# GNN, linear attention and mixture of experts on one core: the routing tail in five parts, and each expert tile's first weights loaded for the tile

**Profiler page.** How to read it: one execution, slowest core, us unless ns; L and a number is a source line. 1 busy time by engine, 2 the same in 40 slices (tenths; PEclk the granted TensorE clock), 3 DMA queues, 4 the chain that set the end, 5 groups by cost and what they waited for, 6 DMA issues and landing times.

```text
span 1378.5 us, 24985 instructions
## 1 busy us (share of the span) xinstructions
PE 1246.6 (90%) x7388; PEld 961.7 (70%) x7389; DVE 740.3 (54%) x2024; ACT 595.7 (43%) x1551; POOL 566.7 (41%) x538
## 2 busy tenths in 40 slices
PE   8999998799899999999999838792999999999996
PEld 6544444466666677777776517791999999999995
DVE  6831221477878798888887777501333333333331
ACT  2323332356665666666665625400433333333331
POOL 0000004777777777777777100364222222222222
PEclk9999999889999999999998965555999999999998
DMA  6333444445545545545444338322122222222221
GB/s 237 157 126 139 154 192 149 126 131 144 138 138 138 138 136 140 136 133 143 133 134 134 122 154 335 110 90 76 31 35 35 38 38 35 36 37 38 35 36 22
DMA packets 69728, 155.06 MB, mean 112 GB/s; under 512 B 14845, under 2 KB 41845, under 8 KB 64143
## 3 DMA queue, kind: packets, MB, share of 16 engines
q0 software_dynamic: 30816, 70.11, 21.8%
q1 hardware_dynamic: 38832, 83.92, 17.2%
HBM read 108.03 MB, written 45.95 MB: 112 GB/s over the span
## 4 chain that ended last, share of the span: by engine, by line
PE 61%; DVE 10%; POOL 3%; issue 3%; ACT 1%; DMA 1%; DVEq 0%; ACTq 0%; POOLq 0%; SPq 0%
PE psum L1442 59%; DVE arena L871 2%; POOL expert_rows L571 2%; POOL expert_rows L576 2%; DVE arena L882 1%; PE psum L1671 1%; PE psum L1711 1%; DVE arena L861 1%; DMA expert_rows<-arena 1%; ACT arena L1332 1%; DVE arena L1022 1%; DVE arena L1018 1%; PE psum L1662 0%; DVE arena L864 0%; DVE arena L827 0%
## 5 line engine op out<-in xcount | busy, mean ns | idle before, releaser
L1442 PE MATMUL psum<-arena 128*128 128x128 f32 (+9 forms) x6827 | 1186.7, 320 | 53.2 <-DVE arena L882 30.9
L1442 PEld LDWEIGHTS psum<-arena 128*128 128x128 f32 (+4 forms) x6827 | 900.1, 180 | 304.2 <-issue 188.2
L561 POOL DMA_INDIRECT arena<-node_rows,idx_i x416 | 412.2, 991 | 138.3 <-issue 122.5
L585 POOL DMA_INDIRECT out<-arena x56 | 96.2, 1717 | 324.5 <-DVE arena L1244 286.1
L1425 ACT ACTIVATE arena<-psum,arena 128x128 f32<-128x128 f32 x448 | 126.2, 371 | 197.9 <-PE psum L1442 197.7
L871 DVE TENSOR_TENSOR arena<-arena 128x256 f32<-128x256 f32 x416 | 148.3, 418 | 2.0 <-ACT arena L1395 2.0
L1332 ACT COPY arena<-psum 128x792 f32 x104 | 85.1, 818 | 144.1 <-PE psum L1442 144.0
L1241 DVE TENSOR_TENSOR arena<-psum,arena 128x256 f32<-128x256 f32 x56 | 23.8, 425 | 222.7 <-PE psum L1442 222.7
L1326 ACT ACTIVATE arena<-iota_r,ndl 128x128 f32<-128x128 f32 x416 | 132.3, 394 | 0.8 <-issue 0.8
L1291 ACT COPY arena<-psum 128x512 f32<-128x512 f32 x100 | 58.3, 587 | 115.7 <-PE psum L1442 115.6
L1233 DVE TENSOR_SCALAR arena<-arena 128x1024 f32 x112 | 79.6, 753 | 42.0 <-PE psum L1442 25.7
(11 more groups left out here) (238 smaller groups left out, 702.2 us busy)
## 6 DMA issues: line engine op xcount, KB each, us to landing
node_rows<-arena SPq DMA_DIRECT2D x24, 1056.0 KB, 3.9
arena<-in_w SPq DMA_DIRECT2D x16, 1024.0 KB, 8.9
arena<-local_destinations SPq DMA_DIRECT2D x52, 256.0 KB
arena<-expert_rows SPq DMA_DIRECT2D x56, 130.0 KB, 2.0
arena<-node_rows,idx_i POOLq DMA_INDIRECT x416
arena<-item_runs SPq DMA_DIRECT2D x26, 128.0 KB
out<-arena SPq DMA_DIRECT2D x1, 3072.0 KB
arena<-in_x SPq DMA_DIRECT2D x4, 640.0 KB, 15.3
```

Of the source, the lines that this page charges most:

```text
L561: g.indirect_dma_start(out=ring[:, place(n, k), :], out_offset=None, in_=h_tab, in_offset=bass.IndirectOffsetOnAxis(ap=idx_i[:, i:i + 1], ...
L585: g.indirect_dma_start(out=out, out_offset=bass.IndirectOffsetOnAxis(ap=tok_u[:, par:par + 1], axis=0), in_=y_out[:, par], in_offset=None, ...
L1442: return t_.matmul(o, lhsT, rhs, start=first, stop=last, **kw)
```

**Starting point.**

| | before |
|---|---|
| time, median of 3 | 1381.98 us (1381.38 to 1383.66) |
| profiled execution | 1380.42 us |
| its span | 1378.5 us |
| mean granted TensorE clock | 0.919 |
| TensorE busy (matmul) | 1246.6 us, 90% |
| TensorE weight load busy | 961.7 us, 70% |
| VectorE busy | 740.3 us, 54% |
| ScalarE busy | 595.7 us, 43% |
| GpSimd busy | 566.7 us, 41% |
| HBM read, written | 108.03 MB, 45.95 MB |

**Task.**

```python
xn = _layernorm(x)
x = x + gnn(xn, ...) + mix(xn, ...)            # 50,000 edges, 8 types; linear attention
# mixture of experts, on layernorm(x), which it normalizes once more for the experts
def _L0_ffn_ref(x, Wr, br, ln_g, ln_b, W1, b1, W2, b2):
    logits = xt @ Wr + br                      # 256 x 8
    probs = softmax(logits)
    top_p, top_idx = top_k(probs, 2)
    weights = top_p / top_p.sum(axis=-1, keepdims=True)
    xn = (xt - mean(xt)) * rsqrt(var(xt) + 1e-5)
    xe = xn[None] * ln_g[:, None, :] + ln_b[:, None, :]
    h = gelu(einsum('end,edh->enh', xe, W1) + b1[:, None, :])     # W1: 8 x 256 x 1024
    y = einsum('enh,ehd->end', h, W2) + b2[:, None, :]            # W2: 8 x 1024 x 256
    out = (weights[:, :, None] * y_of_the_two_chosen).sum(axis=1)
x = x + ffn(layernorm(x), ...)
```

**Change tried.** The tail is cut into five parts of five tiles (CH). VectorE combines and normalizes part c + 1 before it chooses and routes part c; the ranks are carried from part to part; GpSimd scatters the rows of a part, both choices, as soon as it is routed. A row now carries all 8 gate values (XW grows from 260 to 268 elements), so nothing is rewritten between the choices. The normalized rows and the doubly normalized rows are both made by ScalarE from x, with two scales; the softmax is replaced by one exponential of the second's difference to the first.

W1 is no longer kept in SBUF. SyncE loads the 1 MB of a tile's expert from HBM for each of the 56 tiles, behind the tile's rows, into one of four buffers. The gain and the bias of the norm are applied when the transposed rows are copied out of PSUM (two operations of 128 by 128 in place of one of 128 by 256), so VectorE's scaling of W1 and TensorE's product of W1 with the norm's bias are gone.

```diff
-XW = D + 4
+XW = D + X + 4
+CH = 5
...
-            def load_w1(e):
-                sp.dma_start(w1_sb[:, e], w1[e].rearrange("p (c f) -> p c f", c=KC)).then_inc(w1_loaded, 16)
-
...
-            sp.wait_ge(q_made, NT)
-            for e in range(3):
-                load_w1(e)
...
             sp.wait_ge(x1_ready, 1)
-            for e in range(3, X):
-                load_w1(e)
             sp.dma_start(out[0:(NT - 1) * P, :].rearrange("(j p) d -> p j d", p=P), x_sb[:, 0:NT - 1, :]).then_inc(out_init, 16)
             sp.dma_start(out[(NT - 1) * P:N, :], x_sb[0:LASTN, NT - 1, :]).then_inc(out_init, 16)
...
+                experts = load_values(ENG.SP, ftab[0:1, bass.ds(4 * turn, 4)], X - 1)
                 sp.wait_ge(sent, 16 * 2 * NT)
                 sp.wait_ge(out_init, 16 * (4 + X))
                 for n in range(4):
                     sp.wait_ge(tile_done, 4 * turn + n + 1)
                     sp.dma_start(xg[:, n], x_rows[bass.ds(r_regs[n], P), :]).then_inc(xg_in[n], 16)
+                    sp.dma_start(w1_now[:, n].rearrange("p c f -> p (c f)"),
+                                 w1[bass.ds(experts[n], 1)].rearrange("e p f -> p (e f)")).then_inc(w1_in[n], 16)
...
-            s1_u, s2_u = slot_u
-            pool.wait_ge(send_ready, 1)
-            pool.wait_ge(xs_normed, NT)
-            for j in range(NT):
-                n = P if j < NT - 1 else LASTN
-                g.indirect_dma_start(out=x_rows, out_offset=bass.IndirectOffsetOnAxis(ap=s1_u[0:n, j:j + 1], axis=0),
-                                     in_=xs[0:n, j, :], in_offset=None).then_inc(sent, 16)
-            pool.wait_ge(send_ready, 2)
-            for j in range(NT):
-                n = P if j < NT - 1 else LASTN
-                g.indirect_dma_start(out=x_rows, out_offset=bass.IndirectOffsetOnAxis(ap=s2_u[0:n, j:j + 1], axis=0),
-                                     in_=xs[0:n, j, :], in_offset=None).then_inc(sent, 16)
+            for c in range(NT // CH):
+                pool.wait_ge(routed, c + 1)
+                for j in range(CH * c, CH * c + CH):
+                    pool.wait_ge(rows_normed, j + 1)
+                    n = P if j < NT - 1 else LASTN
+                    for w in range(2):
+                        g.indirect_dma_start(out=x_rows, out_offset=bass.IndirectOffsetOnAxis(ap=slot_u[0:n, w, j:j + 1], axis=0),
+                                             in_=xs[0:n, j, :], in_offset=None).then_inc(sent, 16)
...
+            def combine(c):
+                some = slice(c * CH * H, (c + 1) * CH * H)
+                iv = inv[:, some]
+                step(v.tensor_scalar(iv, cells[:, some, DH], 1e-12, None, ALU.add))
+                step.settle()
+                step(v.reciprocal(iv, iv))
+                step.settle()
+                part = cells[:, some, 0:DH]
+                step(v.tensor_tensor(part, part, iv.unsqueeze(2).broadcast_to([P, CH * H, DH]), ALU.mult))
+                step.settle()
+                to = x_sb[:, c * CH:(c + 1) * CH, :].rearrange("p j (h d) -> p (j h) d", h=H)
+                step(v.tensor_tensor(to, to, part, ALU.add))
+                step.settle()
+                if c == NT // CH - 1:
+                    dve.sem_inc(x1_ready, 1)
...
+            def spreads(c):
+
+                some = slice(c * CH, (c + 1) * CH)
+                for j in range(c * CH, (c + 1) * CH):
+                    step(v.bn_stats(stats_z[:, j, :], x_sb[:, j, :]))
+                step.settle()
...
+            def choose(c):
+                some = slice(c * CH, (c + 1) * CH)
+                lg = pr[:, some]
+                dve.wait_ge(logits_made, CH * (c + 1))
+                step(v.tensor_tensor(lg, psum[:, BANK[c], 0:CH * X].rearrange("p (t x) -> p t x", x=X), x_row(br_sb), ALU.add))
+                step.settle()
...
+                v.tensor_reduce(runner[:, some], lg, AX, ALU.max).then_inc(second_found, 1)
+                dve.wait_ge(second_found, c + 1)
...
+            def route(c):
+                some = slice(c * CH, (c + 1) * CH)
+                dve.wait_ge(second_raised, c + 1)
...
+                dve.wait_ge(ranked, c + 1)
+                step(v.tensor_tensor(rank, psum[:, 7, 0:CH * X].rearrange("p (t x) -> p t x", x=X), x_row(offset), ALU.add))
+                step.settle()
+                step(v.tensor_tensor(marked, top[:, c], rank.unsqueeze(1).broadcast_to([P, 2, CH, X]), ALU.mult))
+                step.settle()
+                step(v.tensor_reduce(slot_f, marked, AX, ALU.add))
+                step.settle()
+                step(v.tensor_copy(slot_u[:, :, some], slot_f))
+                step.settle()
...
+            combine(0)
+            spreads(0)
...
+            scales(0)
...
+            for c in range(NT // CH):
+                if c + 1 < NT // CH:
+                    combine(c + 1)
+                    spreads(c + 1)
+                choose(c)
+                if c + 1 < NT // CH:
+                    scales(c + 1)
+                route(c)
...
-            dve.wait_ge(sent, 16 * NT)
-            step(v.tensor_copy(xs[:, :, D], w2c))
-            step.settle()
-            dve.sem_inc(send_ready, 1)
...
 
-            def copy_xT(i, par):
+            def copy_xT(i, par, e_reg):
                 dve.wait_ge(xgT_made, i + 1)
-                v.tensor_copy(xgT[:, par], psum[:, 0, 0:D].rearrange("p (a n) -> p a n", a=KC)).then_inc(xgT_copied, 1)
-
-            def scale_w1(i, par, e_reg):
-                if not isinstance(i, int) or i > 1:
-                    dve.wait_ge(f1_made, 2 * i - 2)
-                for c in range(KC):
-                    last = v.tensor_scalar(w1_now[:, par, c], w1_sb[:, bass.ds(e_reg, 1), c, :].rearrange("p a f -> p (a f)"),
-                                           ln_cols[:, 0, bass.ds(e_reg, 1), c], None, ALU.mult)
-                last.then_inc(w1_scaled, 1)
+                for a in range(KC):
+                    last = v.tensor_scalar(xgT[:, par, a], psum[:, 0, a * P:(a + 1) * P], ln_cols[:, 0, bass.ds(e_reg, 1), a],
+                                           ln_cols[:, 1, bass.ds(e_reg, 1), a], ALU.mult, ALU.add)
+                last.then_inc(xgT_copied, 1)
...
+            def normed(c):
+                act.wait_ge(scales_ready, c + 1)
+                for j in range(c * CH, (c + 1) * CH):
+                    if j >= 2:
+                        act.wait_ge(yT_made, j - 1)
+                    x_tile(c, j, 0, y_ring[:, j % 2]).then_inc(y_made, 1)
+                    if j > c * CH:
+                        copy_yT(j - 1)
+                copy_yT((c + 1) * CH - 1)
+
+            def rows_of(c):
+                for j in range(c * CH, (c + 1) * CH):
+                    x_tile(c, j, 1, xs[:, j, 0:D]).then_inc(rows_normed, 1)
+
+            def raise_second(c):
+                some = slice(c * CH, (c + 1) * CH)
+                act.wait_ge(second_found, c + 1)
+                a_.activation(e2[:, some], runner[:, some], ACT.Exp).then_inc(second_raised, 1)
+
+            roots_of(0)
+            for c in range(NT // CH):
+                normed(c)
+                if c + 1 < NT // CH:
+                    roots_of(c + 1)
+                rows_of(c)
+                raise_second(c)
...
-            pe.wait_ge(w1_loaded, 16 * X)
-            pe.wait_ge(ln_loaded, 32)
-            for e in range(X):
-                for f in range(FC):
-                    for c in range(KC):
-                        last = mm(psum[:, 0, e * FC + f:e * FC + f + 1], w1_sb[:, e, c, f * P:(f + 1) * P], ln_cols[:, 1, e, c:c + 1], c == 0, c == KC - 1)
-                last.then_inc(w1_used, 1)
...
+            def ranks(c):
+                par = c % 2
+                pe.wait_ge(counted, c + 1)
+                before_ = passed[:, par].rearrange("p x t -> p t x")
+                mm(psum[:, 7, 0:CH * X], upper, seen[:, par, :, 1:].rearrange("p x t -> p t x"), True, False)
+                last = mm(psum[:, 7, 0:CH * X], ones[:], before_[:, 0:CH], False, True)
+                if c == NT // CH - 1:
...
+            for c in range(NT // CH):
+                turn_y(c * CH)
+                for j in range(c * CH, (c + 1) * CH):
+                    if j + 1 < (c + 1) * CH:
+                        turn_y(j + 1)
+                    logits(j)
+                ranks(c)
...
-                pe.wait_ge(w1_scaled, i + 1)
+            def hidden(i, slot, turn):
+                par = slot % 2
+                pe.wait_ge(w1_in[slot], 16 * (turn + 1))
                 pe.wait_ge(xgT_copied, i + 1)
                 for n in range(2):
                     for k in range(FC // 2):
                         f = n * FC // 2 + k
                         for c in range(KC):
                             last = mm(psum[:, 1 + 2 * par + n, k * P:(k + 1) * P],
-                                      w1_now[:, par, c, f * P:(f + 1) * P],
+                                      w1_now[:, slot, c, f * P:(f + 1) * P],
```

(209 more changed lines are left out.)

180 lines of the change are left out of this document (31 added, 149 removed).

**Forecast.** The prediction took the serial tail (807.2 to 959.3 us) as what changes, bounded by GpSimd's 64 us of scatters, with the PE-bound loop staying. Hidden matmuls starting at 920 instead of 959.3 take 39 us off: 1342 us, range 1326 to 1360.

**Effect.** Faster: a run takes 3.6% less time than it did.

The changed kernel takes 1332.36 us (median of 4 runs, 1329.94 to 1334.63) where the kernel before takes 1381.92 us. The ratio is 0.9639, with a 95% interval of 0.9619 to 0.9659: 3.6% faster, or 49.6 us. The profiled execution of the changed kernel is its slowest one, 1334.63 us, with a span of 1332.9 us.

A forecast was written before the change was run, and what follows sets the result against it.

The forecast's parts named there:

- The path: In the tail, GpSimd's 50 scatters are what stays on the path, at 1.28 us each, 64 us.
- The first scatter: In the tail, scattering can start once one part of five is routed: an estimated 26 us, at 833 us.
- The pace of the parts: In the tail, VectorE takes 15 us a part, including waits for ScalarE, against GpSimd's 12.8; scatters end at 907 us.
- The landing: At the tail's end, the last scatters end at 907 us and land at 913; a landing was counted as 6.0 us.
- The first weights: Before the expert loop, 1 MB of weights must load first: 7 us, so hidden matmuls start at 920 us, not 959.3.
- The expert loop: After the tail, 48 matmuls in 7.03 us a tile stay; 1 MB weight loads should hide, buffers freeing four tiles ahead.
- The way to the other side: In the expert loop, weight loads delay rows; PE waits 1 us a tile, 56 us, giving about 1399 us; slower 0.06.

**Why the prediction was right, and which terms were off.**

**The main cause.** The kernel became 49.6 us faster (1381.9 to 1332.4) because routing and scattering now run beside each other, and because TensorE's long product of W1 with the norm's bias, which would then have become the path, is gone. Both are needed, as four more kernels show, run beside 1382.3 us for the kernel before. With all 25 tiles routed in one part and W1 still loaded per tile, the kernel took 1379.9 us, 2.4 less than before. With the five parts and W1 kept in SBUF it took 1360.2 us, 22.1 less. With W1 loaded per tile and the old tail it took 1384.4 us, 2.2 more. The two halves by themselves add to -19.9 us, together they give -49.6. With the five parts, W1 kept and the product left out it took 1340.2 us; the last 7.8 us to the change are taken up under the landing. The prediction had 1342 us, about 40 us less than before, from the same path: GpSimd's scatters started early.

**The path.** The prediction took GpSimd's 50 scatters as what stays on the path, at 1.28 us each, 64 us. The size was right: they took 66.0 us without a pause for lack of work, from 833.05 to 899.07 us. As to the path, it was right to within 0.8 us: a second chain ends that much later. It runs through the routing of all five parts on VectorE and ScalarE, to 884.3 us, and then through small stores on SyncE's queue (see the landing).

**The first scatter.** It was put at 833 us, by adding up combine, statistics, root, logits, choice and route of one part of five tiles. It came at 833.05. Part of that agreement is chance: this execution began its tail 4.3 us later than the one of before that the estimate counted from, so the first part was estimated at 26 us where it took 21.6 (811.48 to 833.05).

**The pace of the parts (mis-sized).** The prediction gave VectorE 15 us a part, with a wait for ScalarE in each, a little over GpSimd's 12.8, so that the last scatter would end at 907. VectorE took 13.1 us a part, and its wait for ScalarE's exponential was 0.5 us in each of the first four. GpSimd was never out of work, and the last scatter ended at 899.07, 8 us before the forecast. The stretch from the tail's first step to the first hidden matmul (the first one with W1 in the expert loop) was forecast at 112.8 us (807.2 to 920) and took 102.6: 8 us of the difference are this pace (74 us from the first scatter to the end of the last forecast, 66.0 measured) and 4.2 us the first part (25.8 and 21.6), against which landing and weights took 2.0 us more than forecast.

**The landing (near in size, another cause).** The prediction counted 6 us from the last scatter's end to its landing. The 6.03 us of the kernel before that it went by run from the scatter's start (948.89 to 954.92); from its end it was 4.5. In the changed kernel 7.6 us pass from the end of the last scatter, 899.07, to the landing that opens the expert loop, 906.68, and the chain of waits ends there in a store of pad rows on SyncE's queue, issued at 896.97 and landed 9.7 us later. (Eight such stores write empty rows behind the last row of each expert; their addresses come out of the last part's routing, at 884.3 us.) They were issued behind the store of x and half of W2, which the combine of the last part releases, and 1 MB of the bias that goes with W2: from 866 to 899 us the DMA engines were busy all the time. The windows show it (the last two columns are the DMA share and GB/s, the one ahead of them TensorE's granted clock):

```profile
866.00:899.00 33.00, 9.76 (x42) 8.66 (x42) 16.36 (x77) 11.05 (x24) 25.36 (x26) 0.50 1.02 365
899.00:907.00 8.00, 0.00 (x0) 0.00 (x0) 0.00 (x0) 0.00 (x0) 0.08 (x1) 0.50 0.47 102
907.00:914.00 7.00, 1.27 (x5) 0.91 (x6) 0.73 (x2) 0.00 (x0) 0.00 (x0) 0.50 0.84 303
914.00:918.00 4.00, 4.00 (x27) 4.00 (x26) 0.73 (x2) 0.48 (x1) 0.00 (x0) 0.68 1.03 415
```

The pads are last by little. GpSimd still issued a scatter every 1.27 us in this crowded stretch, but the scatters took longer to land. The DMA view gives their count and their median time from start to landing, here for 833 to 865 us (DMA share 0.30), for 867 to 898 us (1.02), for the last scatter of the changed kernel, and for the last one of the kernel with five parts, W1 kept and the product left out:

```profile
expert_rows<-arena POOLq DMA_INDIRECT x24, 2.5
...
expert_rows<-arena POOLq DMA_INDIRECT x25, 7.6
...
expert_rows<-arena POOLq DMA_INDIRECT x1, 8.4
...
expert_rows<-arena POOLq DMA_INDIRECT x1, 15.8
```

So the last scatter of the changed kernel landed at 905.9 us (897.52 + 8.4), 0.8 us ahead of the pads: had the pads been in by then, the loop would have opened 0.8 us earlier and no more. Where more stood on the queue both came later. In the kernel with the product left out, whose five late loads of W1 come first, the last scatter landed 101.8 us and the last pad store 107.1 us after the tail's first reciprocal, where it is 94.4 and 95.2 in the changed kernel; it took 1340.2 us where the change takes 1332.4. The Trainium skill, in "DMA: Bandwidth & Descriptors", section "Queues, rings and completion order", says that each DMA engine takes turns between the queues it has work for, a packet at a time, and that within one ring it takes descriptors in order. The trace fits both: the scatters on GpSimd's queue kept landing, in 7.6 us at the median, while about 8 MB of SyncE's queue were under way, and the pads, issued behind these 8 MB, landed after them.

**The first weights (right in size).** The prediction took 7 us from the landing to the first hidden matmul, since 1 MB must now come first. It was 7.4 us (906.68 to 914.07), where it had been 4.3 (954.92 to 959.25). What ended last there was not the weights but the rows of the second tile, which stand behind them on the same queue and which TensorE transposes before the first tile's hidden matmuls. The weights landed at about 913.0 (907.52 + 5.5), these rows at 913.3:

```profile
913.38 0.69 PE L1707 MATMUL psum<-eye,arena 128*128 128x128 f32 x2 [3.62 <-DMA arena<-expert_rows]
```

With W1 per tile alone, the old tail kept, this term is seen by itself: 3.3 us on the path, 2.2 us in the median.

**The expert loop.** It was forecast to stay as it is, its loads hidden by the four buffers. That was right: 418.8 us from the first hidden matmul to the end, before 419.3, with 48 matmuls in 7.03 us per tile in both. The way to the other side, weight loads that hold up the rows and cost 1 us a tile, came about once, for the second tile (3.62 us, above), and not after it: inside the loop the trace shows no wait of TensorE for rows or weights. The DMA share in the loop went from 0.22 to 0.62, and that costs nothing here. The same stretch, before and after:

```profile
1050.00:1150.00 100.00, 100.00 (x695) 93.82 (x694) 36.38 (x84) 34.52 (x113) 23.91 (x14) 1.00 0.22 36
...
1050.00:1150.00 100.00, 100.00 (x692) 93.68 (x691) 21.45 (x69) 36.70 (x116) 21.59 (x14) 1.00 0.62 183
```

**What the prediction passed over.** It didn't name the product of W1 with the norm's bias, 256 matmuls that filled 54.6 us (875.3 to 929.9) of the kernel before:

```profile
875.33 54.61 PE L1442 MATMUL psum<-arena 128*128 128x1 f32 x256
```

Off the path there, it didn't change the sum, since the change removes it. In the kernel's order it stands behind the last ranks, and parts hardly move it: it starts 68.1 us after the tail's first reciprocal in the kernel before and 71.3 us after it with five parts and W1 kept. What moves is the end of the scatters, which no longer covers it: with W1 kept, TensorE's timeline has the product from 878.59 to 933.36, 19 us after SyncE had opened the expert loop at 914.22. Leaving it out of that kernel took 20.0 us off (1360.2 to 1340.2). A reader who had judged the two halves one at a time from the profile of before would have given the second half no worth, and it is worth 27.8 us (1360.2 to 1332.4) once the first is in. That W1 must come from HBM for this was not shown: a kernel that keeps W1 and makes the product elsewhere was not run.

**What to carry to other kernels.**

Where an engine must issue a long row of transfers after another has computed their addresses, cut the computation into parts whose cost is about that of issuing one part's transfers: the first part is then the only one that is seen. Here only five parts and one were run. Before that is counted as a gain, list what the other engines do in the shadow of the stretch that shrinks, and when it can start at the earliest: work that costs nothing there may be the next path, as a 54.6 us product was here. Look also at what stands on the DMA queues when the last transfers of the row are issued. Here 8 MB made the last scatter land in 8.4 us in place of 6.0 and put the small stores that the next stage waits for 0.8 us behind it; with 13 MB it was 15.8 us and 5.3 us. Putting the 4 MB of W2 behind the small stores was not tried.

**What the runs showed of the hardware.**

The product with the bias runs at the lower clock to its end, although TensorE has no idle moment in it. The windows of the kernel before show this stretch, then the idle one, then the first expert matmuls (busy us of TensorE, of its weight load, VectorE, ScalarE and GpSimd, each with its count; granted clock, DMA share, GB/s):

```profile
875.00:930.00 55.00, 55.00 (x259) 54.99 (x258) 10.63 (x40) 3.13 (x7) 33.38 (x35) 0.50 0.30 103
930.00:957.00 27.00, 0.56 (x2) 0.37 (x2) 1.89 (x4) 0.00 (x0) 15.89 (x16) 0.50 0.26 87
957.00:961.00 4.00, 3.06 (x14) 2.73 (x15) 2.08 (x4) 0.00 (x0) 0.00 (x0) 0.50 0.34 94
961.00:966.00 5.00, 5.00 (x38) 5.00 (x38) 1.04 (x2) 3.19 (x9) 0.00 (x0) 0.80 0.01 3
966.00:975.00 9.00, 9.00 (x68) 8.55 (x67) 3.20 (x8) 3.46 (x14) 1.20 (x1) 1.00 0.05 15
```

For 55 us of busy matmuls with a single moving column the granted clock stayed at 0.50 (1.2 GHz). With the expert matmuls of 128 columns, from 959.25 us on, it was 0.80 at the mean from 961 to 966 us and 1.00 (2.4 GHz) from 966 on. With five parts and W1 kept the product again ran at 0.50 from 878 to 934 us.

A scatter of 128 rows of about 1 KB mostly holds GpSimd for 0.96 us and the next one starts 0.30 us later, at a DMA share of 0.30 and of 1.02 alike, while the median time to landing goes from 2.5 to 7.6 us.

The moment at which the tail begins moved by up to 4.9 us between the six profiled executions: 806.6 to 807.3 us in the three kernels that keep W1, and 807.0, 811.0 and 811.5 in the three that load it per tile. One execution of each does not show whether that is more than chance; as the medians follow the paths within 2 us, paths are compared from the tail's own first reciprocal.
